# A macaron block of recurrence and local attention: small stages by pairs of tiles, and the softmax normalised after its product

## The edit

The output projection, the layer norm in the middle, the hidden layer and the way down are done for the two sequences of a tile together (a Pair), with matmuls of 256 columns in place of two of 128. The input's rounded part goes from VectorE to ScalarE and its remainder to GpSimd, also by pairs.

In the softmax GpSimd subtracts the row's extreme ahead of the turn where it divided after the Exp; TensorE turns the differences, and one Exp of 512 columns from PSUM to SBUF takes the place of four Exps with their row sums and of the copy after the turn. The row sums come from a column of ones beside v. The product with v has queries on the partitions, VectorE divides it by the sums, and TensorE turns the result back (turn_o). Inverse norms and inverse standard deviations, powers on GpSimd before, are an Ln and an Exp on ScalarE. The copies of v for the neighbouring window go by DMA. The second bias of the feed-forward half becomes a row of w2. In the recurrence, prefixes are summed as logarithms and taken by Exp. All tables of the order and of the banks are new.

```diff
...
-SHIFT = dict(enumerate((-3.474, 0, 0.002, 1.969, 1.971), start=-1))
+PAIRS = UNITS // SEQS
+SHIFT = dict(enumerate((-80.323, -61.653, -61.647, -59.601, -59.596), start=-1))
 
 
 def start(n):
...
+            def move_values(u):
+                done = moved[u.seq][u.tile]
+                sp.wait_ge(ac_v, u.n + 1)
+                sp.wait_ge(pe_O, due(2 * (u.n - PASS + SEQS + 1)))
+                sp.dma_start(Va[0:64, u.seq, u.tile], Vb[0:64, u.seq, u.tile]).then_inc(done, 16)
+                if u.tile < TPS - 1:
+                    sp.dma_start(Va[64:128, u.seq, u.tile + 1], Vb[64:128, u.seq, u.tile]).then_inc(done, 16)
...
+            def times_v(u, half):
+                bank = BANK["times_v"][half]
+                pe.wait_ge(ac_P, 2 * u.n + 1 + half)
+                if half == 0:
+                    passes = u.n // PASS + 1
+                    pe.wait_ge(moved[u.seq][u.tile], moves_done(u.tile, passes))
+                    if u.tile > 0:
+                        pe.wait_ge(moved[u.seq][u.tile - 1], moves_done(u.tile - 1, passes))
                 pe.wait_ge(*free(bank))
-                for j in range(4):
-                    m = pe.transpose(bank[:, P * j:P * (j + 1)], S[:, u.par, half, j, :], ident)
-                m.then_inc(pe_PT, 1)
-                read[bank.name] = (ac_PT, 2 * u.n + 1 + half)
...
+            def turn_o(u):
+                pe.wait_ge(dv_O, u.n + 1)
+                o = O[:, u.par].rearrange("p h d -> p (h d)")
+                turn(BANK["turn_o"], [o[:, P * c:P * (c + 1)] for c in range(4)], pe_OT, (ac_OT, u.n + 1))
+            def out_proj(p):
+                bank = BANK["out_proj"]
+                pe.wait_ge(ac_OT, SEQS * (p.m + 1))
+                pe.wait_ge(load_2, LOADS_2)
+                pe.wait_ge(*free(bank))
                 for c in range(4):
-                    m = pe.matmul(at["out_proj"][:, 0:DIM], wo[:, u.layer, c, :], OT[:, u.par, c, :],
+                    m = pe.matmul(banks[bank][:, 0:WIDE], wo[:, p.layer, c, :], OT[:, p.par, c],
                                   start=(c == 0), stop=(c == 3))
                 m.then_inc(pe_wo, 1)
-                read[at["out_proj"].name] = (dv_r1, u.n + 1)
...
+            def hidden(p):
+                pe.wait_ge(ac_mT, p.m + 1)
                 pe.wait_ge(set_w1, 1)
-                for n, bank in ((1, at["hidden_gate"]), (0, at["hidden_value"])):
+                for c, (first, rows) in enumerate(CHUNKS):
+                    bank = BANK["hidden"][c]
                     pe.wait_ge(*free(bank))
-                    for c, (first, rows) in enumerate(CHUNKS):
-                        m = pe.matmul(bank[0:rows, P * c:P * (c + 1)],
-                                      w1[:, u.layer, HID * n + first:HID * n + first + rows], mT[:, u.par, :],
+                    for n in (1, 0):
+                        m = pe.matmul(banks[bank][0:rows, WIDE * n:WIDE * (n + 1)],
...
+            def hi(p):
+                if p.layer == 0:
+                    act.wait_ge(ac_y0, p.call * TPS + p.tile + 1)
+                else:
+                    act.wait_ge(dv_y, p.m - TPS + 1)
+                act.wait_ge(pe_v, due(SEQS * (p.m - 1)))
+                copy(hT[:, p.par], Y[:, :, p.cols]).then_inc(ac_hi, 1)
...
+            def norms(u):
+                act.wait_ge(dv_sum, u.n + 1)
+                act.activation(ss[:, u.par], ss[:, u.par], ACT.Ln, scale=float(2.0 ** 16))\
+                    .then_inc(ac_ln, 1)
+                act.wait_ge(ac_ln, u.n + 1)
+                act.wait_ge(dv_mn, due(2 * (u.n - 3)))
+                act.wait_ge(po_k, due(u.n - 3))
...
-            def exps(u, e):
-                act.wait_ge(dv_mn, 2 * u.n + 1 + e)
-                act.wait_ge(dv_rinv, due(2 * (u.n - 1)))
-                for j in range(4):
-                    h = 4 * e + j
-                    m = act.activation(S[:, u.par, e, j, :], S[:, u.par, e, j, :], ACT.Exp, scale=-1.0,
-                                       bias=mn[:, u.par, h:h + 1], accum_out=rsum[:, u.par, h:h + 1])
-                m.then_inc(ac_P, 1)
-            def copy_probs(u, e):
-                act.wait_ge(pe_PT, 2 * u.n + 1 + e)
-                act.wait_ge(pe_O, due(2 * u.n - 1 + e))
-                copy(PT[:, e].rearrange("p j n -> p (j n)"), at[f"probs_{e}"][:]).then_inc(ac_PT, 1)
+                act.wait_ge(pe_S, due(u.n - PASS + SEQS + 1))
+                copy(KT[:, :, u.seq, u.tile, :], banks[BANK["turn_k"]].rearrange("p (c n) -> p c n", c=4))\
+                    .then_inc(ac_kT, 1)
+            def exps(u, half):
+                act.wait_ge(pe_PT, 2 * u.n + 1 + half)
+                act.wait_ge(pe_O, due(2 * (u.n - 2) + 1 + half))
+                act.activation(PT[:, u.par, half].rearrange("p j n -> p (j n)"), banks[BANK[f"probs_{half}"]], ACT.Exp,
+                               scale=-1.0).then_inc(ac_P, 1)
 
...
+            def inverse_std(p):
+                act.wait_ge(dv_ag, p.m + 1)
+                act.activation(mv[:, :, 1], mv[:, :, 1], ACT.Ln, bias=biases[:, 1:2]).then_inc(ac_lv, 1)
+                act.wait_ge(ac_lv, p.m + 1)
+                act.wait_ge(dv_ln, p.m)
+                act.activation(rs[:], mv[:, :, 1], ACT.Exp, scale=-0.5).then_inc(ac_rs, 1)
...
-            def over_sum(u, e):
-                pool.wait_ge(dv_rinv, 2 * u.n + 1 + e)
-                s4 = S[:, u.par, e]
-                pool.tensor_tensor(s4, s4, rinv[:, u.par, 4 * e:4 * e + 4].unsqueeze(2).broadcast_to([P, 4, P]),
-                                   ALU.mult).then_inc(po_P, 1)
+            def lo(p):
+                pool.wait_ge(ac_hi, p.m + 1)
+                pool.tensor_tensor(hT_lo[:, p.par], Y[:, :, p.cols], hT[:, p.par], ALU.subtract).then_inc(po_lo, 1)
 
...
-            def inverse_norms(u):
-                pool.wait_ge(dv_sum, u.n + 1)
-                pool.tensor_scalar(ss[:, u.par], ss[:, u.par], 1e-24, None, ALU.max).then_inc(po_ss, 1)
-                pool.wait_ge(po_ss, u.n + 1)
-                pool.wait_ge(dv_mn, due(2 * (u.n - 3)))
-                pool.tensor_tensor(rn[:, u.n % 4], ss[:, u.par], half_neg[:], ALU.pow).then_inc(po_rn, 1)
...
+            def less(u, half):
+                pool.wait_ge(dv_mn, 2 * u.n + 1 + half)
+                s4 = S[:, u.par, half]
+                least = mn[:, u.par, 4 * half:4 * half + 4].unsqueeze(2).broadcast_to([P, 4, P])
+                pool.tensor_tensor(s4, s4, least, ALU.subtract).then_inc(po_S, 1)
...
-            def input_hi(u):
-                if u.layer == 0:
-                    dve.wait_ge(ac_y0, u.call * TPS + u.tile + 1)
-                else:
-                    dve.wait_ge(dv_y, u.n - PASS + 1)
-                dve.wait_ge(pe_v, due(u.n - 1))
-                dve.tensor_copy(hT[:, u.par], Y[:, u.seq, u.cols]).then_inc(dv_hi, 1)
-            def input_lo(u):
-                dve.wait_ge(dv_hi, u.n + 1)
-                dve.tensor_tensor(hT_lo[:, u.par], Y[:, u.seq, u.cols], hT[:, u.par], ALU.subtract).then_inc(dv_hT, 1)
...
-            def invert_sum(u, e):
-                dve.wait_ge(ac_P, 2 * u.n + 1 + e)
-                dve.wait_ge(po_P, due(2 * (u.n - 1)))
-                dve.reciprocal(rinv[:, u.par, 4 * e:4 * e + 4], rsum[:, u.par, 4 * e:4 * e + 4]).then_inc(dv_rinv, 1)
+                    .then_inc(dv_sq, 1)
...
+            def invert(u):
+                dve.wait_ge(pe_O, 2 * u.n + 2)
+                dve.wait_ge(dv_O, u.n - 1 if u.n else 0)
+                dve.reciprocal(rinv[:, u.par].rearrange("p (b h) -> p b h", b=2), weighted()[:, :, :, DH])\
+                    .then_inc(dv_ri, 1)
+            def spread(u):
+                dve.wait_ge(dv_ri, u.n + 1)
+                dve.wait_ge(pe_OT, due(u.n - 1))
+                inv = rinv[:, u.par].rearrange("p (b h) -> p b h", b=2).unsqueeze(3).broadcast_to([P, 2, 4, DH])
+                dve.tensor_tensor(O[:, u.par].rearrange("p (b h) d -> p b h d", b=2), weighted()[:, :, :, 0:DH], inv,
+                                  ALU.mult).then_inc(dv_O, 1)
+            def residual(p):
+                dve.wait_ge(pe_wo, p.m + 1)
+                dve.wait_ge(pe_mid, due(p.next - TPS + 1))
+                dve.wait_ge(dv_y, due(p.next - TPS + 1))
+                for rows, cols in halves(p):
+                    m = dve.tensor_tensor(Ym[rows, :, cols], by_seq(banks[BANK["out_proj"]][rows, 0:WIDE]),
+                                          Y[rows, :, cols], ALU.add)
+                m.then_inc(dv_r1, 1)
...
-            def window_values(u):
-                dve.wait_ge(ac_v, u.n + 1)
-                dve.tensor_copy(Va[0:64, u.seq, u.tile], Vb[0:64, u.seq, u.tile]).then_inc(dv_vc, 1)
...
```

More of the change, by code:

```diff
@@ L94 @@
+SP_AT = {
+    UNIT: dict(move_values=(-11.143, -11.121)),
+    PAIR: dict(store=7.462),
+    BETWEEN: dict(),
+    NORMS: dict(),
+    ONCE: dict()}
+BANK = dict(qk=(2, 7), values=1, turn_q=0, turn_k=6, scores=(4, 5), probs_0=4, probs_1=5, times_v=(4, 5), turn_o=2,
```

(218 more changed lines are left out.)

672 lines of the change are left out of this document (258 added, 414 removed).

## The program it belongs to

```
x = x + 0.5 * ffn(layernorm(x))
x = x + recurrence(layernorm(x))
x = x + 0.5 * ffn(layernorm(x))

ffn, per layer:  h = shift_token(x);  q, k, v = split(h @ wqkv)          # 8 heads of 64
                 q, k = rotary_xpos(l2norm(q) * qs, l2norm(k) * ksc)
                 sim = 8 * q k^T over the own window of 64 and the one before, masked
                 x = x + (softmax(sim) @ v) @ wo
                 h = layernorm(shift_token(x)) * lg + lb;  a, g = split(h @ w1 + b1)
                 x = x + (a * gelu(g)) @ w2 + b2
recurrence:      a = exp(-8 sigmoid(x Wa + ba) softplus(a_param));  p = max(cumprod(a), 1e-7), shifted
                 h = p * cumsum(x * sigmoid(x Wi + bi) * sqrt(1 - a^2) / p)
```

## The kernel as it stood

| | |
|---|---|
| median of 3 runs | 452.59 us |
| span of the profiled execution, slowest core | 451.4 us |
| spans of the 8 cores | 447.1 to 451.4 us |
| busy: TensorE, VectorE, ScalarE, GpSimd | 364.2, 381.1, 350.7, 330.4 us |
| granted TensorE clock, both dies | 0.964 of full speed |
| chain that ended last: VectorE, GpSimd, no wait seen, TensorE, ScalarE | 30%, 28%, 23%, 9%, 4% |

### Its profile

The page is one execution under the profiler, slowest core; times in us unless marked ns, Lnnn a source line. Parts: engine busy times, 40 slices in busy tenths (PEclk is TensorE's granted clock), DMA queues, the critical chain, the costliest instruction groups (busy, mean ns, idle before and its releaser), DMA issues.

```text
span 451.4 us, 12179 instructions; the slowest of 8 cores (447.1 to 451.4 us)
## 1 busy us (share of the span) xinstructions
PE 364.2 (81%) x3944; PEld 306.5 (68%) x3944; DVE 381.1 (84%) x1437; ACT 350.7 (78%) x1001; POOL 330.4 (73%) x329
## 2 busy tenths in 40 slices
PE   0587769889898989778888596689898989898996
PEld 0366658668686868667776474577777777687885
DVE  2889998998989898988899999997979797987532
ACT  3259767879897979779747796889798979798951
POOL 3799886979696969834737479579797979798310
PEclk9989997999999999989699799899999999999998
DMA  7800000000000000000000000000000000000000
GB/s 204 266 2 1 3 1 1 1 1 2 2 1 2 2 2 2 2 2 1 1 2 0 2 1 0 3 1 2 3 2 1 2 2 1 3 1 13 15 1 25
DMA packets 4062, 6.60 MB, mean 15 GB/s; under 512 B 288, under 2 KB 2720, under 8 KB 4000
## 3 DMA queue, kind: packets, MB, share of 16 engines
q1 hardware_dynamic: 4000, 5.82, 4.2%
HBM read 5.30 MB, written 0.52 MB: 13 GB/s over the span
## 4 chain that ended last, share of the span: by engine, by line
DVE 30%; POOL 28%; issue 23%; PE 9%; ACT 4%; DMA 2%; SPq 1%; DVEq 1%; POOLq 0%; ACTq 0%
POOL rn L722 8%; POOL rot L715 7%; POOL S L706 5%; DVE S L836 5%; DVE Va L895 3%; DVE hT L797 3%; POOL rs L737 3%; POOL rot L729 3%; DMA rope<-in_consts 2%; DVE rot L811 2%; DVE Y L868 2%; DVE rsin L811 2%; DVE Ym L889 2%; PE bank L473 2%; DVE rinv L824 2%
## 5 line engine op out<-in xcount | busy, mean ns | idle before, releaser
L594 ACT ACTIVATE S<-S,mn 128x128 f32<-128x128 f32 x256 | 99.3, 393 | 1.5 <-DVE mn L836 1.0
L722 POOL TENSOR_TENSOR rn<-ss,half_neg 128x16 f32<-128x16 f32 x32 | 94.3, 2945 | 2.7
L706 POOL TENSOR_TENSOR S<-S,rinv 128x512 f32<-128x512 f32 x64 | 66.6, 1042 | 30.4 <-DVE rinv L824 30.4
L715 POOL TENSOR_TENSOR rot<-rot,rsin 128x512 f32<-128x512 f32 x64 | 85.4, 1350 | 1.4 <-DVE rsin L811 1.4
L836 DVE CUSTOM_DVE_ANT_0 S<-bank,cst,rn 128x128 f32<-128x128 f32 x256 | 73.4, 344 | 0.2
L371 PE MATMUL bank<-wqkv_hi,hT 128*128 128x512 f32 x96 | 47.1, 491 | 18.4 <-DVE hT_lo L801 14.0
L564 ACT ACTIVATE sq<-bank 128x512 f32<-128x512 f32 x64 | 36.2, 599 | 28.0 <-DVE ss L818 18.7
L473 PE MATMUL bank<-mT,w 128*128 128x128 f32 (+1 forms) x384 | 51.0, 285 | 3.5 <-ACT mT L558 2.0
L473 PEld LDWEIGHTS bank<-mT,w 128*128 128x128 f32 (+1 forms) x384 | 47.5, 187 | 5.6 <-ACT mT L558 2.4
L594 ACT ACTIVATION_READ_ACCUMULATOR S<-S,mn 128x1 f32 x256 | 49.1, 192 | 0.0
L387 PE MATMUL bank<-cst,rot 128*128 128x128 f32 x256 | 39.9, 280 | 6.6 <-DVE mn L836 3.9
(11 more groups left out here) (131 smaller groups left out, 1024.7 us busy)
## 6 DMA issues: line engine op xcount, KB each, us to landing
rope<-in_consts SPq DMA_DIRECT2D x2, 512.0 KB, 9.4
w_in<-in_wqkv SPq DMA_DIRECT2D x3, 256.0 KB, 7.2
w_in<-in_wqkv SPq DMA_DIRECT2D x1, 768.0 KB, 12.6
w<-in_w SPq DMA_DIRECT2D x2, 341.0 KB, 10.8
xs<-in_x SPq DMA_DIRECT2D x1, 512.0 KB, 6.2
wo<-in_wo SPq DMA_DIRECT2D x1, 512.0 KB, 10.1
out<-xs SPq DMA_DIRECT2D x4, 128.0 KB, 1.8
w<-in_w SPq DMA_DIRECT2D x1, 384.0 KB, 11.8
```

The lines of the kernel that those rows point to most:

```text
L594: m = act.activation(S[:, u.par, e, j, :], S[:, u.par, e, j, :], ACT.Exp, scale=-1.0, bias=mn[:, u.par, h:h + 1], accum_out=rsum[:, u.par, ...
L706: pool.tensor_tensor(s4, s4, rinv[:, u.par, 4 * e:4 * e + 4].unsqueeze(2).broadcast_to([P, 4, P]), ALU.mult).then_inc(po_P, 1)
L715: pool.tensor_tensor(c4[:, heads], c4[:, heads], s4[:, heads, 1::-1, :], ALU.add).then_inc(po_add, 1)
L722: pool.tensor_tensor(rn[:, u.n % 4], ss[:, u.par], half_neg[:], ALU.pow).then_inc(po_rn, 1)
```

## Expected

The prediction took VectorE's queue and GpSimd's delays, above all its powers, to bind. A fuller TensorE was to save 34 us and faster roots about 6 us: 452.6 - 40 = 412 us, range 388 to 434.

## Measured

The edit cost 24.1% of the run time.

The changed kernel takes 561.68 us (median of 4 runs, 559.71 to 562.61) where the kernel before takes 452.41 us beside it: a ratio of 1.241, 95% interval 1.2385 to 1.2439. It was forecast to be faster, and it is 24% slower.

A forecast was written before the change was run, and what follows sets the result against it.

The forecast's parts named there:

- replaces them by short ScalarE work: GpSimd's powers, 94 us by their largest group, leave GpSimd and become short work on ScalarE, which has room for it.
- the 200 to 230 us that were forecast for it: Estimated busy time of ScalarE, and of GpSimd too, after the change; both should fall far from binding.
- The strongest way to the other side: Ln and Exp pairs swap tables, pair-wise stages lengthen the chain between layers; ScalarE binds, about 465 us; slower 0.09.
- VectorE was to fall to about 337 us: VectorE loses copies, input rounding, remainders, reciprocals and halves, gains division and small work: about 337 us of 381.
- the division: New work on VectorE, priced as the rope product of the same shape, 32 x 0.67 = 21 us.
- TensorE was to stay near 364 us and become the bound: TensorE gains 128 turns, 20 us, and gets about as much back from pairs and the dropped bias.
- Its share between loading and the last units: TensorE's share rises from 0.83 to about 0.91, so 392 us become 358 us, 34 us less.
- The powers on GpSimd: A power of 2.9 us in every unit, named above all among GpSimd's delays between VectorE's stages that bind.

## Review

### Why the prediction was wrong

**The main cause.** Roots were moved from powers on GpSimd to an Ln and an Exp on ScalarE, and each of these calls had ScalarE's function table loaded again: 149 loads of 1.283 us in the changed kernel against 35 in the kernel before. With nothing altered but a single table set that serves both Ln and Exp (34 loads), the changed kernel takes 421.7 us instead of 561.7; with the same set loaded 151 times it takes 568.3 us again (one run). The 115 loads are worth 140 us, 109 us of which are the measured loss and 31 us a gain that they hid.

**The step that failed: "replaces them by short ScalarE work".** The prediction moved GpSimd's powers to ScalarE and gave what they became there no term of its own. The work itself is as short as was said: Ln and Exp of the inverse norms of q and k are 0.22 and 0.31 us, those of the inverse standard deviations 0.30 and 0.20 us, and ScalarE stands at 261.7 us without the extra loads, above the 200 to 230 us that were forecast for it but far below the 350.7 us before. The term left out of the sum was the loads, 115 x 1.283 = 148 us of ScalarE's time. The trace of the kernel before did show what a load costs, 1.283 us in each of its 35; the sum did not ask how many there would be.

The Trainium skill, "ScalarE: Activation LUTs", section "Table sets: the hidden batching unit", says that an Ln followed by an Exp needs one load, since one set holds both. The trace of the changed kernel disagrees: a load stands ahead of all 32 Ln and all 32 Exp of the norms. The set exists, as the run with 34 loads shows, but the loads placed automatically in the changed kernel did not use it; it served where the program loaded it itself.

**The strongest way to the other side had half of the mechanism and the wrong price.** The prediction gave 0.09 to a slower kernel: if every Ln and Exp pair swapped tables and the pair-wise stages lengthened the chain between layers, ScalarE would bind again, at about 465 us. The loads came, but the pair-wise stages did not make the kernel slow (with 34 loads the same stages are 7% faster than the kernel before), and ScalarE did not bind: it was busy 73% of the span. The price was 561.7 us, as the waits tell it, because the delays pass on from engine to engine, each of which runs a fixed order. While ScalarE loads for a layer norm, VectorE stands at the normalisation that needs the root (47.4 us over 16 pairs, 2.2 us without the extra loads), all its later work stands behind that, and TensorE waits for VectorE (43.0 us). While it loads for the norms of q and k, the rounding of the next pair's input stands behind them in its queue, GpSimd's remainder of that input is late, and TensorE waits for the remainder (37.5 us, 5.5 us without). Loads added at the norms alone cost 0.95 us each (53 loads, 472.1 us), those at the layer norms and in the recurrence 1.54 us each (64 loads, 520.2 us), and the two increments, 148.9 us together, add up to the 146.6 us of both at once. In this pipeline the delays add up load by load, and room on the engine does not absorb them. That the fixed order is what passes them on is read from the waits; no run with another order was made.

**A second cost came with it.** TensorE's same 3672 instructions took 405.7 us with the loads and 368.4 us without. Part of that rise is time at the lower of its two clocks, 1.2 GHz, behind a wait: in the changed kernel the granted clock was 1.00 of 2.4 GHz from 122.7 to 124.6 us, TensorE then stood idle for 1.96 us, and from 127.3 to 129.4 us the granted clock was 0.50 and a matmul of 512 columns took 0.63 us that had taken 0.40. In the stretch of the recurrence TensorE was busy 67% of the time with the loads and the granted clock averaged 0.79; without them 85% and 0.93, and in the stretch ahead of it, busy all through, 1.00. How much of the 140 us is the clock's was not tried.

**What was right.** VectorE was to fall to about 337 us and measured 329.0; GpSimd to 200 to 230 us and measured 199.1, just under it; the division was priced at 0.67 us and took 0.686; TensorE was to stay near 364 us and become the bound, with 412 us in all. Without the extra loads that is what happens: TensorE at 368.4 us, full in the steady stretches (55.00 of 55.00 us, 108.19 of 110.00 us), 421.7 us, inside the stated range. Its share between loading and the last units was to rise from 0.83 to 0.91 and is 0.93 there (342.5 us busy from 28 to 395 us). The powers on GpSimd were named as what bound before, which was not tried on that kernel; with powers and everything else of the change the kernel takes 468.9 us, 47 us more than with Ln and Exp from one set, and 3.5% more than the kernel before. So the gain hangs on the roots, as far as this run shows: how much of those 47 us comes from where the powers were put in GpSimd's order was not tried.

### What to carry to other kernels

Before moving work to ScalarE, list its functions in queue order and count the table loads between them: a call of 0.2 us can bring 1.28 us with it, and the count is in the built program before anything runs. Where two functions alternate, look for one set that serves both and check that it is the set in fact loaded. Price a delay by who waits behind it in the fixed orders, not by the room on the engine that causes it.

### What the runs showed of the hardware

A table load takes 1.283 us even when the set that it loads is already there (151 loads, 193.7 us in all). The next activation follows within 0.02 us of the load's end (a load from 133.27 for 1.28 us, the Exp at 134.57). The Trainium skill, "ScalarE: Activation LUTs", section "What ACT_TABLE_LOAD costs", gives about 1283 ns for the load and about 1380 ns for a drain at each switch; the first agrees, and of the second this trace shows nothing in ScalarE's queue: the load starts within 0.02 us of the end of the Ln ahead of it.
